# Products of half the partitions for both classes of sums, and the fifth hot field behind tile 1's rows

### What is the reference?

```python
def _cin_layer(x_prev, x0, W, b):
    return jnp.einsum('bik,bjk,hij->bhk', x_prev, x0, W) + b[None, :, None]
...
e = jnp.stack([tbl_0[ids[:, 0]], ..., tbl_25[ids[:, 25]]], axis=1)   # 1024 x 26 x 32
x1 = _cin_layer(e, e, W1, b1)
x2 = _cin_layer(x1, e, W2, b2)
z = jnp.sum(jnp.concatenate([x1, x2], axis=1), axis=-1)
h = jnp.concatenate([z, dense_ctx], axis=1)
h = jnp.maximum(h @ W_top1 + b_top1, 0.0)
h = jnp.maximum(h @ W_top2 + b_top2, 0.0)
y = h @ W_top3
```

### What does the change do?

Class 1 is now also cut by halves of the partitions: per r each class takes two products, 64 partitions by all its rows of pairs (75 and 123), the halves into two neighbouring banks. Class 0 is no longer cut by rows of pairs. Class 1 has 3 fills of 11, 11 and 10 rows instead of 5 of up to 7, and one drain now reads two banks for either class. The hot groups are six instead of five: field 3 alone before tile 0's z, field 4 inside tile 1 ahead of the hidden layer, fields 5 and 6 after it, field 7 as before. VectorE makes field 4's one-hots behind the rows of tile 1 instead of between them; the ids of fields 6 and 7 and of the warm field go to other places in SBUF. ScalarE makes the last columns of `blocks` of tile 1 ahead of keeping z of tile 0.

```diff
-HOT_GROUPS = ((0, 1), (2,), (3, 4), (5, 6), (7,))
-HOT_BANKS = (7, 6, 5, 6, 5)
+HOT_GROUPS = ((0, 1), (2,), (3,), (4,), (5, 6), (7,))
+HOT_BANKS = (7, 6, 5, 1, 6, 5)
...
-FILLS = [(1, r0, min(7, R - r0)) for r0 in range(0, R, 7)] + [(0, r0, 8) for r0 in range(0, R, 8)]
-FILL_BANKS = (2, 3, 4, 5, 2, 4, 2, 4, 2)
+FILLS = [(1, r0, min(11, R - r0)) for r0 in range(0, R, 11)] + [(0, r0, 8) for r0 in range(0, R, 8)]
+FILL_BANKS = (2, 4, 2, 4, 2, 4, 2)
...
-FILL_AFTER = (0, 0, 0, 0, 1, 4, 5, 6, 7)
+FILL_AFTER = (0, 0, 1, 2, 3, 4, 5)
...
-                 slot_a, slot_a, slot_b, slot_a, slot_b, slot_a)
-        slot_after = (None, None, None, 2, None, 3, 4, 5)
-        warm_slots = (slot_b,)
+                 slot_a, slot_a, slot_b, slot_a, slot_c, slot_b)
+        slot_after = (None, None, None, 2, None, 3, None, 4)
+        warm_slots = (slot_a,)
...
             early_s(1)
-            make_one_hot(4)
             early_m(1)
             early_l(1)
             early_r(1)
+            make_one_hot(4)
             make_one_hot(5)
...
                 for r in range(r0, r0 + n):
-                    if c:
-                        last = pe.matmul(fill_by_half(k)[:, r - r0], pairs[c][:, r, :],
-                                         blocks[:, r, :, cols].rearrange("p (h q) c -> p h q c", h=HALVES),
+                    for h in range(HALVES):
+                        half = slice(h * PH, (h + 1) * PH)
+                        last = pe.matmul(banks[0:ROWS[c], FILL_BANKS[k] + h,
+                                               (r - r0) * (QH * COLS[c]):(r - r0 + 1) * (QH * COLS[c])],
+                                         pairs[c][half, r, :], blocks[half, r, h * QH:(h + 1) * QH, cols],
                                          start=True, stop=True)
-                        continue
-                    for w0 in range(0, ROWS[c], HALF_ROWS):
-                        ws = slice(w0, min(w0 + HALF_ROWS, ROWS[c]))
-                        for h in range(HALVES):
-                            half = slice(h * PH, (h + 1) * PH)
-                            last = pe.matmul(banks[ws, FILL_BANKS[k] + h,
-                                                   (r - r0) * (QH * COLS[c]):(r - r0 + 1) * (QH * COLS[c])],
-                                             pairs[c][half, r, ws], blocks[half, r, h * QH:(h + 1) * QH, cols],
-                                             start=True, stop=True)
...
                 sums_fill(g, t, P2_FILLS + 1)
+                if first:
+
+                    hot(3)
                 hidden1(g, t - 1, first)
                 if first:
 
-                    hot(3)
+                    hot(4)
...
             first_columns(0, 1)
+            last_columns(0, 1)
             keep_z(0, 0)
-            last_columns(0, 1)
```

More of the change, by code:

```diff
@@ L144 @@
 BANK = 512
-HALVES, HALF_ROWS = 2, 64
+HALVES = 2
 QH, PH = Q // HALVES, P // HALVES
-FILLS = [(1, r0, min(7, R - r0)) for r0 in range(0, R, 7)] + [(0, r0, 8) for r0 in range(0, R, 8)]
-FILL_BANKS = (2, 3, 4, 5, 2, 4, 2, 4, 2)
+FILLS = [(1, r0, min(11, R - r0)) for r0 in range(0, R, 11)] + [(0, r0, 8) for r0 in range(0, R, 8)]
+FILL_BANKS = (2, 4, 2, 4, 2, 4, 2)
 P2_FILLS = sum(c for c, _, _ in FILLS)
-FILL_AFTER = (0, 0, 0, 0, 1, 4, 5, 6, 7)
+FILL_AFTER = (0, 0, 1, 2, 3, 4, 5)
 TURN_ORDER = (*range(U_P2M, REST_UNIT), *range(U_P2M))
@@ L158 @@
 PACKED_TURNS = (REST_UNIT - U_P2M) // 4
-assert max(n * COLS[c] * (Q if c else QH) for c, _, n in FILLS) <= BANK and US <= BANK and max(ROWS) <= P
+assert max(n * COLS[c] * QH for c, _, n in FILLS) <= BANK and US <= BANK and max(ROWS) <= P
 def weights_of(unit):
@@ L272, in dlrm_tower @@
         slot_a, slot_b = sb("hot_idx", [P, HOT_W[2]], I32)[:, :], dense_sb[:, 0:HOT_W[4]].bitcast(I32)
+        SLOT_C0 = WARM_TABLES0 + len(WARM) * WARM_CHUNKS * K
+        slot_c = u_flat[:, SLOT_C0:SLOT_C0 + HOT_W[6]].bitcast(I32)
         slots = (wt1_z[:, :, :].rearrange("h l n -> h (l n)").bitcast(I32),
                  wt2_sb[:, :, :].rearrange("h m n -> h (m n)").bitcast(I32),
-                 slot_a, slot_a, slot_b, slot_a, slot_b, slot_a)
-        slot_after = (None, None, None, 2, None, 3, 4, 5)
-        warm_slots = (slot_b,)
+                 slot_a, slot_a, slot_b, slot_a, slot_c, slot_b)
+        slot_after = (None, None, None, 2, None, 3, None, 4)
+        warm_slots = (slot_a,)
         banks = ctx.enter_context(nc.psum_tensor("banks", [P, 8, BANK], F32))
@@ L376, in u @@
             return bass.AP(u_mem, j * US + col, [[FIELDS * US, P], *map(list, dims)])
[L378 to L382, removed]
         block = ctx.enter_context(nc.Block())
@@ L390, in load_hot_ids @@
                     sp.wait_ge(dense_made, len(DENSE_PARTS))
+                if i == 6:
+                    sp.wait_ge(turn_made, TURNS)
                 if slot_after[i] is not None:
@@ L397, in load_warm_ids @@
             def load_warm_ids(i):
-                sp.wait_ge(hot_ready, (6 + 1) * HOT_PARTS)
+                sp.wait_ge(hot_ready, (5 + 1) * HOT_PARTS)
                 n = Q * hot_n(i)
@@ L484, in _ @@
             load_hot_tables(4)
+            load_hot_tables(5)
             move_sums(0, 0, before=False)
@@ L852, in _ @@
             make_one_hot(7)
-            dve.wait_ge(hot_kept, 4)
+            dve.wait_ge(hot_kept, 5)
             for t in range(HOT0, TILES):
@@ L1006, in tile @@
                 for k in range(P2_FILLS):
-                    if FILL_BANKS[k] == WARM_BANK and HOT0 < t <= HOT0 + len(WARM):
+                    if WARM_BANK - FILL_BANKS[k] in range(HALVES) and HOT0 < t <= HOT0 + len(WARM):
                         pe.wait_ge(warm_kept, t - HOT0)
-                    if FILL_BANKS[k] == HOT_BANKS[4] and t == HOT0:
+                    if HOT_BANKS[5] - FILL_BANKS[k] in range(HALVES) and t == HOT0:
                         pe.wait_ge(hot_kept, len(HOT_GROUPS))
@@ L1024, in tile @@
                 if first:
-                    pe.wait_ge(hot_kept, 4)
+                    pe.wait_ge(hot_kept, 5)
                 z2_packed(g, t)
@@ L1030, in tile @@
                 if first:
-                    hot(4)
+                    hot(5)
                 if HOT0 <= t < HOT0 + len(WARM):
@@ L1151, in drain @@
                 act.wait_ge(bank_filled, fill(g, t, k + 1))
[L1152 to L1155, removed]
+                made = banks[0:ROWS[c], FILL_BANKS[k]:FILL_BANKS[k] + HALVES, 0:n * QH * COLS[c]]
                 act.activation(
@@ L1189, in drains @@
                         keep_hot(3)
+                        keep_hot(4)
                     if k == P2_FILLS + 2:
@@ L1197, in tile @@
                 if first:
-                    keep_hot(4)
+                    keep_hot(5)
                 keep_h2(g, t - 1)
```

### Where does the old version spend its time?

The page is one execution under the profiler, slowest core; times in us unless marked ns, Lnnn a source line. Parts: engine busy times, 40 slices in busy tenths (PEclk is TensorE's granted clock), DMA queues, the critical chain, the costliest instruction groups (busy, mean ns, idle before and its releaser), DMA issues.

```text
span 242.2 us, 9268 instructions
## 1 busy us (share of the span) xinstructions
PE 221.4 (91%) x4107; PEld 199.1 (82%) x4107; DVE 158.8 (66%) x438; ACT 125.9 (52%) x236; POOL 154.1 (64%) x162
## 2 busy tenths in 40 slices
PE   0599989767898799999999999999999999999995
PEld 0266548667777798999999899999999999999994
DVE  6979799999999959991692089059319707911001
ACT  0187755457606533843674367358439626735221
POOL 5777777777777777777777777777777774000000
PEclk9999999999999999999999999999999999999999
DMA  5950011872541251222130213213122221210200
GB/s 124 368 188 14 11 16 28 236 207 68 145 137 16 64 117 26 62 32 57 22 80 14 64 22 72 50 27 76 35 47 45 49 58 18 62 38 15 61 4 1
DMA packets 15043, 16.80 MB, mean 69 GB/s; under 512 B 4977, under 2 KB 12866, under 8 KB 15003
## 3 DMA queue, kind: packets, MB, share of 16 engines
q1 hardware_dynamic: 10043, 13.66, 20.4%
q0 software_dynamic: 4960, 2.55, 7.1%
HBM read 10.51 MB, written 0.00 MB: 43 GB/s over the span
## 4 chain that ended last, share of the span: by engine, by line
PE 80%; DVE 8%; DMA 4%; ACT 4%; issue 2%; SPq 1%; DVEq 0%
PE banks L921 22%; PE banks L912 14%; PE banks L904 14%; PE banks L889 7%; PE banks L960 4%; PE banks L986 4%; PE banks L952 3%; PE banks L953 3%; PE banks L1059 2%; DMA sums<-sums 2%; DMA dense_sb<-in_dense_t 2%; DVE u_mem L589 2%; DVE u_mem L741 2%; DVE wr_mem L589 2%; ACT sums L1156 2%
## 5 line engine op out<-in xcount | busy, mean ns | idle before, releaser
L519 POOL DMA_INDIRECT rows<-in_tbl,idx x155 | 152.5, 984 | 48.0 <-issue 46.6
L1156 ACT ACTIVATE sums<-banks 75x504 f32<-75x504 f32 (+2 forms) x72 | 49.7, 703 | 40.2 <-PE banks L912 24.9
L921 PE MATMUL banks<-sums,wr_mem 115*128 115x128 f32 (+3 forms) x496 | 60.2, 277 | 0.1
L921 PEld LDWEIGHTS banks<-sums,wr_mem 115*128 115x128 f32 (+3 forms) x496 | 57.1, 192 | 1.0 <-issue 0.3
L737 DVE TENSOR_TENSOR h_sb<-banks,h_dense 128x512 f32<-128x512 f32 x7 | 4.8, 692 | 56.2 <-PE banks L953 56.2
L1128 ACT ACTIVATE blocks<-feats 32x640 f32<-32x640 f32 (+1 forms) x64 | 36.3, 567 | 9.6 <-DVE banks L620 8.8
L904 PE MATMUL banks<-blocks,pairs 128*75 128x72 f32 x512 | 36.1, 229 | 3.7 <-ACT blocks L1128 3.7
L904 PEld LDWEIGHTS banks<-blocks,pairs 128*75 128x75 f32 x512 | 35.3, 147 | 4.7 <-issue 2.8
L912 PE MATMUL banks<-blocks,pairs 64*59 64x54 f32 (+1 forms) x2048 | 36.5, 219 | 2.4 <-issue 1.9
L912 PEld LDWEIGHTS banks<-blocks,pairs 64*59 64x59 f32 (+1 forms) x2048 | 33.6, 132 | 5.4 <-issue 3.4
L637 DVE TENSOR_TENSOR pairs<-banks,feats 128x512 f32<-128x512 f32 (+3 forms) x32 | 33.8, 1056 | 0.0
(11 more groups left out here) (79 smaller groups left out, 216.6 us busy)
## 6 DMA issues: line engine op xcount, KB each, us to landing
rows<-in_tbl,idx POOLq DMA_INDIRECT x155, 2.5
sums<-sums SPq DMA_DIRECT2D x8, 216.0 KB
hot_tables<-in_tbl SPq DMA_DIRECT2D x8, 125.0 KB
sums<-sums SPq DMA_DIRECT2D x8, 120.0 KB
wr_mem<-in_w_t SPq DMA_DIRECT2D x1, 896.0 KB, 8.7
wr_mem<-in_w_t SPq DMA_DIRECT2D x1, 768.0 KB, 6.7
hot_idx<-in_hot_ids SPq DMA_DIRECT2D x2, 384.0 KB, 5.7
dense_sb<-in_hot_ids SPq DMA_DIRECT2D x2, 384.0 KB, 3.7
```

The lines of the kernel that those rows point to most:

```text
L519: pool.indirect_dma_start(rows[t % 2][:, f * K:(f + 1) * K], None, tables[f], bass.IndirectOffsetOnAxis(ap=idx[t % 2][:, f:f + 1], axis=0) ...
L921: last = pe.matmul(z_ps[:, 1, :], wr[0:n, unit, :], sums[0:n, unit, :], start=(start and unit == units[0]), stop=(unit == Z2_LAST[-1]))
L1156: act.activation(sums[0:ROWS[c], UNIT0[c]:UNIT0[c] + COLS[c], :].rearrange("w c (h n) -> w h c n", h=HALVES)[:, :, :, r0 * QH:(r0 + n) * Q ...
```

### How long did it take before?

| | before |
|---|---|
| time, median of 3 runs | 243.41 us (243.37 to 248.02) |
| the profiled execution's own time | 244.0 us |
| its span | 242.2 us |
| TensorE matmuls busy | 221.4 us (91%), 4107 instructions |
| TensorE weight loads busy | 199.1 us (82%) |
| VectorE busy | 158.8 us (66%) |
| ScalarE busy | 125.9 us (52%) |
| GpSimd busy | 154.1 us (64%) |
| granted TensorE clock | full in all 40 slices |

### What happened to the run time?

The edit cost 11.0% of the run time.

The changed kernel takes 270.74 us (270.25 to 271.17, 4 runs) against 243.43 us before (243.37 to 248.02, 4 runs). By the fast runs, which leave out the one of 248.02 us, it takes 1.110 times as long, 95% interval 1.107 to 1.113. Its span is 269.4 us where it was 242.2.

What follows compares the result with a forecast made beforehand. GpSimd's gathers were taken to set the pace from tile 3 on, with TensorE's sums counting behind tile 7's start. 2.1 us from the earlier start plus 2.4 us behind it gave 4.5 us, so 238.9 us, range 237.0 to 241.6.

Steps and rivals of the forecast that it cites:

- Class 0, forecast 95 to 115 ns per row of samples: Class 0's sums: two wide products take 95 to 115 ns per row, not 134, saving 0.6 to 1.2 us a tile.
- Class 1, forecast 70 to 80 ns per row of samples: Class 1's sums: two side-by-side half products take 70 to 80 ns per row, not 135, saving 1.8 us a tile.
- The way to the other side: Sums of the last tile: wide half-partition loads no faster, two-bank drains and later one-hots delay; nothing won there, 244 us.
- The hot fields: Fifth field's one-hots leave the place before tile 1's rows: its sums start some 5 us earlier, 3 us only moved.
- The gathers as a cap: GpSimd's gathers set the pace from tile 3 on, so tile 7 starts only 1.6 to 2.6 us earlier.
- The sizes of before: Times before the change: class 1 4.3 us a tile (36.1 us in 8 tiles), 135 ns per row; class 0 134.

### Why was the prediction wrong?

The main cause: with 123 rows of pairs in each product, TensorE takes 7.16 us a tile for class 0 instead of 4.30, because with only 54 moving columns a product is paced by loading its stationary operand, and the load goes by the number of rows of pairs in it: at the full clock a recorded load of 123 is 184 ns long, one of 75 is 144. Putting class 0 alone back into products of 64 and 59 rows of pairs brought the time from 270.7 to 243.8 us.

- **Class 0, forecast 95 to 115 ns per row of samples, measured 223.** This is the step that failed: the forecast had two wide products, one on each half of the partitions, take less time than the four quarter products, which took 134 ns. The runs show the other side: with 75 instead of 123 rows of pairs and the same 54 moving columns a recorded matmul came every 35.9 ns instead of 55.9; with 36 instead of 54 moving columns it stayed at 55.6. With the products of the upper half of the partitions left out, half as many took the same 3.57 us for half a tile. So one half of the array is held 111.6 ns by 123 rows of pairs and 2 x 35.9 = 71.8 ns by 75: 0.83 ns for each row of pairs, as the recorded loads differ too (40 ns for 48). The quarter products of before held each quarter 4 x 16.8 = 67 ns, four at once; at 0.83 ns a row, 64 rows would be 63 ns, and nothing here explains the other 4. Joining two quarters side by side nearly doubled the rows in a load (64 to 123) and took away the second load beside it. The runs vary the rows of pairs and so show that the pace goes by them; that it is the load and not another cost per row rests on the recorded loads. The Trainium skill, "TensorE: Matmul & The Clock Gate", section "LDWEIGHTS (loading the stationary operand)", says a weight load takes its columns divided by 1.2 in ns, and that the contraction rows don't matter. By that rule 123 would take 102.5 ns and 75 would take 62.5, as estimates; the traces agree in the difference, with about 9 ns on top of each, and 75 rows of pairs loaded for 147 ns in the record over all 128 partitions and for 144 over 64.
- **Class 1, forecast 70 to 80 ns per row of samples as two products of half the partitions, measured 139, where one full product took 135.** The same step. Cutting the partitions in half does not shorten the load of 75 rows of pairs: each of the two products holds its half for 69.4 ns per record, as the one full product held the whole array for 67.5. Two at once, twice as many: nothing won.
- **The way to the other side** named the wide weight loads, but priced them at "nothing is won", 244 us. A warning stood in the trace of the kernel before: its full product of 75 rows of pairs and 72 columns took 67.5 ns per record, and its quarters of 64 rows and 54 columns held their quarter for 67 ns too. A quarter fewer columns to stream and the same time speaks against streaming as what sets it. The same trace records weight loads of 130 ns for 59 stationary columns, 134 for 64, 147 for 75 and 192 for 128, so a wider load had a price there.
- **The clock was not in the forecast.** In tile 0 of the changed kernel it stood at half from about 47.3 to 71 us, and the sums took 19.70 instead of 11.60 us. With class 0 in quarters it stayed full through the same sums and was at half for 3.4 us behind them.
- **The hot fields.** Moving the one-hots of the fifth field behind tile 1's rows was forecast to start tile 1's sums some 5 us earlier, of which 3 us only moved. That step held. With that part alone, tile 1's sums began 4.9 us earlier and tile 2's 1.9 us, and 1.6 us were left in the time. In the changed kernel it is buried: tile 1's sums begin at 85.3 us instead of 80.0.
- **The gathers as a cap: wrong in place.** The forecast had GpSimd's gathers set the pace from tile 3 on, so that tile 7 could start only 1.6 to 2.6 us earlier than before. With the slower sums the last gather started 20 us before VectorE turned what it brings. In the kernel with the hot fields' part alone, tile 7 started 1.6 us earlier and VectorE waited for no late gather. Where the gathers did hold was tile 1, by 3.6 us. What would have happened with products as fast as forecast was not tried.
- **The sizes of before.** The forecast's 4.3 us a tile for class 1 is not the 36.1 us of the whole run divided by eight, as it has it. 135 and 134 ns per row of samples are those of undisturbed late tiles (4.32 and 4.30 us). The busy times over the whole run, 36.1 and 35.9 us in eight tiles, give 141 and 140. This changes nothing in the outcome.

By the starts of the sums in the two traces, the 27.2 us by which the span grew lie as follows. Tile 1's sums begin 5.3 us later (85.30 against 80.02). Tile 1 then takes 5.1 us longer, with 3.0 us of moved one-hots in it (so much longer it took with the hot fields' part alone). Tiles 2 to 6 take 2.3 to 3.1 us longer each, 13.7 together, and from tile 7's sums to the end it is 3.1 us. In tile 0 the 8.1 us of clock and the 2.9 us of class 0 stand against the 4.9 us of the hot fields and against waits that the kernel before had there (2.4 us before tile 1's sums among them); how much each wait took up was not separated.

Class 1 in halves against one product, with class 0 in quarters in both, was measured beside different runs of the kernel before: 243.77 against 243.42 us, and 242.70 against 244.37, ratios 1.0009 and 0.9935 with intervals of 0.004 and 0.003 either way. So the halves, with the fills and drains that go with them, cost about 1.8 us, give or take 1.2.

### What carries over to other kernels?

For small products count two times, the one for streaming the moving columns and the one for loading the stationary columns, and take the larger, per part of the array that works by itself. In this case's traces a product of 128 stationary columns came every 112 ns with 128 moving columns (28 records in 3.13 us) and every 313 ns with 358 (52 records busy 16.3 us), so there streaming set the pace; with 36 to 54 moving columns and 75 to 123 stationary ones it was the load. How the two join where they are close was not measured.

Cutting the contraction into halves did not shorten the load (139 ns against 135). Stationary operands of 59 and 64 columns side by side held their part of the array for 67 ns, one of 123 for 111.6, so putting such parts together gives that up. When a trace has two shapes with the same stationary columns, different moving columns and the same spacing, streaming is not what sets it.

### What did the runs show of the hardware?

The clock fell while TensorE was recorded busy all the time. With class 0's products on the lower half of the array only, TensorE is recorded busy for 85.00 of the 85 us from 105 to 190 us, and the mean granted clock there is 0.86; the changed kernel is recorded as busy in the same 85 us, at 1.00. Two stretches of the former (stretch, length, PE busy with its records, granted clock, DMA share, GB/s):

```profile
118.00:122.50 4.50, 4.50 (x134) 1.00 0.08 14
134.00:138.00 4.00, 4.00 (x21) 0.50 0.08 14
```

In three kernels whose class 0 products keep the same pace at the full clock, products of 123 rows of pairs with 54 moving columns, with 36, and with 54 in half of the array only, TensorE is recorded busy 94, 94 and 95% of the span, but the mean granted clock is 0.955, 0.944 and 0.842. The page of the kernel with 36 moving columns, part 2 (the changed kernel's clock is full from about 71 us to its end):

```profile
PEclk9999999856999999998699779999997999999999
```

The lower clock stretches the work as well: 6.78 us at half clock against 3.57 for the same 32 records. The Trainium skill, "TensorE: Matmul & The Clock Gate", section "What's actually happening", says the clock gate goes by how busy TensorE has been. The traces don't show that from the recorded busy time: from 105 to 190 us it is the same in the kernel whose clock fell and in the one whose clock stayed full.

The fall in tile 0 is not tied to products of 123 rows of pairs. It came at 47.3 us, while class 1's products of 75 ran, 1.2 us of waiting having ended at 45.08; with class 0 cut to 75 rows of pairs it came too, at 46.3. With class 0 in quarters, after the same class 1 products and a similar wait, the clock stayed full there and fell only at 56.2; eight of that kernel's ten runs have a mean granted clock of 0.985 to 0.993, against 1.00 in eight of ten with the hot fields' part alone. Why it fell where it did stays open.
